# The low half of each leaf pair moved from GpSimd to VectorE

**Trace summary.** The page is one execution under the profiler, slowest core; times in us unless marked ns, Lnnn a source line. Parts: engine busy times, 40 slices in busy tenths (PEclk is TensorE's granted clock), DMA queues, the critical chain, the costliest instruction groups (busy, mean ns, idle before and its releaser), DMA issues.

```text
span 279.1 us, 3722 instructions
## 1 busy us (share of the span) xinstructions
PE 254.8 (91%) x1160; PEld 197.1 (71%) x1176; DVE 175.4 (63%) x381; ACT 191.4 (69%) x291; POOL 200.4 (72%) x157
## 2 busy tenths in 40 slices
PE   7899369899999899899998999899989999999994
PEld 2578358677777688678775778678767777778762
DVE  3987274986667456755766556754766656666563
ACT  2298243989769568796479568777587767677871
POOL 2489922499767977877696868787767887876780
PEclk9799859999999999999999999999999999999999
DMA  7900000000000000000000000000010001001001
GB/s 222 372 0 4 0 0 0 0 4 0 0 1 2 0 0 0 2 1 0 0 0 0 0 0 0 0 0 0 2 39 0 0 2 38 0 0 40 0 0 38
DMA packets 5197, 5.35 MB, mean 19 GB/s; under 512 B 384, under 2 KB 4672, under 8 KB 4928
## 3 DMA queue, kind: packets, MB, share of 16 engines
q1 hardware_dynamic: 4672, 4.78, 5.0%
q10 hardware_dynamic: 512, 0.40, 0.5%
HBM read 4.14 MB, written 1.05 MB: 19 GB/s over the span
## 4 chain that ended last, share of the span: by engine, by line
PE 49%; POOL 23%; DVE 10%; issue 9%; ACT 3%; DMA 2%; another core or an unknown queue 1%; POOLq 1%; SPq 0%; DVEq 0%
PE ps L910 18%; POOL al L331 11%; PE ps L872 6%; PE ps L874 6%; PE ps L873 6%; POOL mask L291 4%; PE ps L906 3%; POOL factor L286 3%; POOL brs L324 2%; DVE side L667 2%; DMA xs<-in_x 2%; PE ps L787 2%; DVE stats L560 2%; ACT ah L479 1%; DVE dec L659 1%
## 5 line engine op out<-in xcount | busy, mean ns | idle before, releaser
L331 POOL TENSOR_TENSOR al<-act_buf,ah 128x1024 fp32r<-128x1024 f32 x63 | 150.3, 2398 | 47.1 <-ACT ah L479 46.8
L465 ACT ACTIVATE act_buf<-ps,col_sb 128x512 f32<-128x512 f32 x64 | 43.5, 686 | 57.9 <-PE ps L906 36.0
L479 ACT CAST ah<-act_buf 128x1024 fp32r<-128x1024 f32 x63 | 66.2, 1051 | 2.1
L872 PE MATMUL ps<-xh,win_lo 128*128 128x512 f32 (+1 forms) x128 | 57.7, 451 | 0.0
L910 PE MATMUL ps<-ah,wout_lo 128*128 128x512 f32 x128 | 51.9, 406 | 0.0
L910 PE MATMUL ps<-ah,wout_hi 128*128 128x512 f32 x128 | 50.6, 395 | 0.0
L873 PE MATMUL ps<-xl,win_hi 128*128 128x512 f32 (+1 forms) x128 | 50.5, 395 | 0.0
L874 PE MATMUL ps<-xh,win_hi 128*128 128x512 f32 (+1 forms) x128 | 50.5, 395 | 0.0
L684 DVE SCALAR_TENSOR_TENSOR act_buf<-ps,col_sb,side 128x512 f32<-128x512 f32 x64 | 45.1, 747 | 3.1 <-DVE side L674 2.2
L910 PE MATMUL ps<-al,wout_hi 128*128 128x512 f32 x128 | 40.9, 399 | 3.8 <-POOL al L331 3.8
L659 DVE TENSOR_SCALAR dec<-ps,col_sb 128x512 bf16<-128x512 f32 x32 | 24.0, 749 | 25.4 <-PE ps L874 21.2
(11 more groups left out here) (108 smaller groups left out, 307.7 us busy)
## 6 DMA issues: line engine op xcount, KB each, us to landing
xs<-in_x SPq DMA_DIRECT2D x4, 256.0 KB, 4.7
act_buf<-in_w_in SPq DMA_DIRECT2D x1, 1024.0 KB, 7.4
act_buf<-in_w_out SPq DMA_DIRECT2D x1, 1024.0 KB, 9.3
out_tokens<-xs SPq DMA_DIRECT2D x3, 256.0 KB, 2.3
bits<-in_bits_c SPq DMA_DIRECT2D x1, 576.0 KB, 10.2
sq_sb<-in_squares ACTq DMA_DIRECT2D x1, 256.0 KB, 4.4
out_tokens<-xs SPq DMA_DIRECT2D x2, 128.0 KB, 1.9
qk_sb<-in_q_k ACTq DMA_DIRECT2D x1, 64.0 KB, 3.4
```

Of the source, the lines that this page charges most:

```text
L331: nc.gpsimd.tensor_tensor(al[:, a, :, :], act_buf[:, a, :, :], ah[:, a, :, :].bitcast(F32), ALU.subtract).then_inc(low_ready, 1)
L465: nc.scalar.activation(act_buf[:, t % ABUF, j, :], ps[j][:], ACT.Silu, bias=bias[:, 4 * q + j:4 * q + j + 1]).then_inc(inner_acts, 1)
L479: nc.scalar.copy(ah[:, a, :, :], act_buf[:, a, :, :]).then_inc(high_ready, 1)
L872: nc.tensor.matmul(bank, lo, rhi, start=start, stop=False)
```

**Old kernel.**

| view | reading |
|---|---|
| busy, whole span | PE 254.8 (91%), DVE 175.4 (63%), ACT 191.4 (69%), POOL 200.4 us (72%) |
| low halves on GpSimd | 63 of 2398 ns, 150.3 us; idle ahead of them 46.8 us until ScalarE's cast |
| TensorE waiting for a low half | 3.8 us on matmuls, 6.0 us on weight loads |
| chain that ended last | PE 49%, POOL 23%, DVE 10%, issue 9%, ACT 3% |
| a mixing round, 142 to 173 us | PE 29.26, DVE 19.62, ACT 22.32, POOL 24.04 of 31 us |
| storing rounds, 206 to 260 us | PE 53.73, DVE 33.57, ACT 40.11, POOL 39.88 of 54 us |
| in a mixing round besides | statistics 0.87 us (twice), four normalising steps 1.65 us (twice) |

**Reference program.**

```python
def ffn(oldx, W_in, b_in, W_out):        # 8 trees of depth 7, 255 nodes each
    logits = x @ W_in.T + b_in
    decisions = (logits > 0)
    acts = silu(logits)
    for d in range(7):                   # walk down: one node a level stays active
        current = left or right child of current, by decisions
        dmap = dmap + one_hot(current)
    return (acts * dmap) @ W_out.T
x = x + attn_a(layernorm(x))
x = x + ffn(layernorm(x))
x = x + attn_b(layernorm(x))
x = x + ffn(layernorm(x))
```

**Modification.** The semaphore of all low halves is split into one for the inner and one for the leaf pairs. GpSimd keeps the inner low halves. VectorE forms the leaf ones: that of a unit is issued behind the next unit's decision and ahead of its right side. The last leaf pair was on VectorE before and stays as it was.

```diff
@@ gpsimd @@
             def low(i, t):
                 s, a = STEPS * i + t, t % ABUF
                 pool.wait_ge(high_ready, s + 1)
                 nc.gpsimd.tensor_tensor(al[:, a, :, :], act_buf[:, a, :, :], ah[:, a, :, :].bitcast(F32),
-                                        ALU.subtract).then_inc(low_ready, 1)
+                                        ALU.subtract).then_inc(inner_low, 1)
...
-                if not (isinstance(i, int) and i == ROUNDS - 1 and q == UNITS - 1):
-                    low(i, 2 * q + 1)
@@ scalar, silu_inner @@
-                wait(act, low_ready, STEPS * i + t - ABUF + 1)
+                wait(act, inner_low, n - 1)
@@ vector, leaves @@
-                wait(dve, low_ready, STEPS * i + t - ABUF + 1)
+                wait(dve, leaf_low, n - 1)
@@ vector @@
+            def low(i, t):
+
+                s, a = STEPS * i + t, t % ABUF
+                dve.wait_ge(high_ready, s + 1)
+                nc.vector.tensor_tensor(al[:, a, :, :], act_buf[:, a, :, :], ah[:, a, :, :].bitcast(F32),
+                                        ALU.subtract).then_inc(leaf_low, 1)
...
                 decide(i, q)
+                if q:
+                    low(i, 2 * q - 1)
+                elif not (isinstance(i, int) and i == 0):
+                    low(i - 1, STEPS - 1)
@@ tensor, outputs @@
-                pe.wait_ge(low_ready, s + 1)
+                pe.wait_ge(*((inner_low, leaf_low)[t % 2], UNITS * i + t // 2 + 1))
```

More of the change, by code:

```diff
@@ L211, in hybrid_kernel @@
         high_ready = sem("high_ready")
-        low_ready = sem("low_ready")
+        inner_low = sem("inner_low")
+        leaf_low = sem("leaf_low")
         acts_used = sem("acts_used")
```

**After the run.** Run time went up by 9.1%.

The changed kernel takes 305.14 us, median of four runs, against 279.98 us for the kernel before on the same chip: a ratio of 1.0911, 95% interval 1.0857 to 1.0965. That is 25 us slower.

The account below looks back on a forecast made before the run. TensorE set the storing period of 6.04 us; the change was to put a ring of about 6.9 us in its place. Terms of +8, +11, about +2 and -2 us were stated as about +18, giving 297 us, range 286 to 306.

Parts of the forecast that it names:

- a ring through VectorE's program order: Leaf subtraction ahead of the next right side waits for a cast behind that unit's right side; storing sum about 6.9 us.
- The storing units: Storing rounds: about 6.9 us a unit against TensorE's 6.04, about +8 us over ten units.
- The exclusion: VectorE's two-tile fp32 subtraction and a GpSimd operation seem to exclude each other; GpSimd ends about 0.3 us behind the leaf cast.
- The mixing rounds and the attention round: Statistics and normalisation lengthen the mixing ring: about +3 us a round, +11 us over four; attention round about 2 us more.
- The tail: End of the kernel, waiting for two low halves in a row: the change gives back 2 us.
- The sum: Whole kernel: all terms together stated as about +18 us, for 297 us.
- The strongest counter-case: Leaf cast early, VectorE seldom waits, TensorE sets the mixing rounds too: about 272 us; any faster result was given 0.06.

**Why the prediction was right, and where it missed.**

**The main cause is a ring through VectorE's program order, and it was predicted.** VectorE runs its instructions in the order of the program. Placed ahead of the next unit's right side, the subtraction of the leaf low half made that right side wait for ScalarE's leaf cast, which comes behind the unit's own right side, left side, inner SiLU, inner cast and leaf SiLU. In the last storing unit the right side began 0.43 us after the start of the penalty matmuls that it waits for in the kernel before (266.57 to 267.00), and 3.01 us after it in the changed kernel (286.51 to 289.52), directly behind the subtraction. In an ordinary storing unit the changed kernel's trace has 5.34 us from the right side to the subtraction and 1.42 from there to the next right side, 6.76 us, where TensorE needs 6.04. The result was 305.14 us against 279.98. With the same subtraction on VectorE, only issued behind the left side, the unit was back at 6.04 us and the kernel took 279.55 us. With the wait kept in its place but the subtraction given back to GpSimd, it took 280.90: neither the work nor the wait costs more than 0.7 us by itself, their sum around the ring does.

**The storing units: right.** The prediction summed the ring to about 6.9 us, and to +8 us in all, for ten units. Measured were 6.76 in an ordinary unit, 0.72 us longer than before, and +8.6 us over the storing stage, of which the first unit, with work of the last mixing round in it, has 1.2. Its 1.2 us for the subtraction, scaled from a longer one, was measured as 1.21 to 1.23 us wherever GpSimd was not in the way. The Trainium skill, page VectorE: DVE Perf Modes, section on the TRN2 errata, gives (N+151)/0.96 ns for an fp32 addition of two tensors, which for 1024 columns would be an estimate of 1.224 us. The trace agrees with that figure, for a subtraction.

**The exclusion: right, and rightly called an addition.** The prediction read from one slow mask step that a subtraction of two fp32 tiles on VectorE and a GpSimd operation exclude each other, and put about 0.3 us a unit on it. In the changed kernel the subtraction took 1.48 to 1.50 us in the storing units where GpSimd's was still running; one that began 0.41 us before GpSimd's end took 0.28 us more than the 1.22 that it takes alone. With GpSimd's inner subtraction cut to four of 512 columns of each half it took 1.23, the unit 6.50 us, and the kernel 300.10 us. The Trainium skill, page SBUF — State Buffer, section Who interferes with whom, says that a VectorE instruction with two SBUF inputs contends with a GpSimd instruction that reads SBUF. The trace agrees for the subtraction.

**The mixing rounds and the attention round: right in kind, a little short.** About +3 us a round and +11 us in all were predicted for the mixing rounds, for the statistics and the normalisation that lie on the ring as well. The four rounds got 12.6 us longer, 3.15 us each. The chain through one of them (142.89 to 177.18 us in the changed kernel) does hold statistics, 0.89 and 0.79 us, and a normalisation, 1.55 us; it runs around the ring for two of the four units and mostly through TensorE's matmuls for the other two. The attention round was put at about +2 us and got 2.85 us longer.

**The tail: wrong.** The prediction gave 2 us back at the end, because the kernel before, as it read the trace, waits there for two low halves in a row. From the last right side to the end it became 1.7 us longer, 13.78 us against 12.10. The lines on which this hangs, before and then after:

```profile
270.36 2.37 POOL L331 TENSOR_TENSOR al<-act_buf,ah 128x1024 fp32r<-128x1024 f32 x1 [1.26 <-ACT ah L479]
272.78 0.73 PE L910 MATMUL ps<-al,wout_hi 128*128 128x512 f32 x2 [1.17 <-POOL al L331]
```
```profile
292.86 2.38 POOL L333 TENSOR_TENSOR al<-act_buf,ah 128x1024 fp32r<-128x1024 f32 x1 [4.34 <-ACT ah L479]
295.29 1.22 PE L921 MATMUL ps<-al,wout_hi 128*128 128x512 f32 x2 [0.38 <-POOL al L333]
```

Before, GpSimd had already been idle for 1.26 us when the last inner cast released its subtraction, so there was no queue of two to shorten; TensorE waits for this one subtraction, and the change leaves it on GpSimd. From the last right side to its end takes 5.73 us before and 5.72 after, and 5.74 us where VectorE subtracted behind the left side and the whole tail took 12.12: nothing is given back even with the ring open. The 1.7 us more lie behind that point. From there to the copy of the result TensorE runs the same eight matmuls, in 2.22 us before, at a granted clock of 1.00, and in 3.87 us after, at 0.50; the last section shows how the clock fell.

**The sum.** The four terms, +8, +11, +2 and -2 us, add up to 19, not to the 18 that the prediction states. The error of almost 4 us in the tail, 1.6 us in the mixing rounds and 0.9 in the attention round are most of the 8 us between the predicted 297 and the measured 305.14, which lies only just inside the stated range of 286 to 306.

**The strongest counter-case was too good.** It allowed for 272 us if VectorE seldom had to wait, from about 1.7 us a mixing round of TensorE's idle time and the tail. In the kernel with the subtraction behind the left side VectorE does seldom wait, and a mixing round took 30.59 us (143.06 to 173.65) against 30.88, the whole kernel 0.3% less. TensorE's waits did not go away with GpSimd's load: there its output matmuls wait 3.7 us for VectorE's low halves and 1.2 for GpSimd's, where they had waited 3.8 us for GpSimd's alone.

**What to carry to other kernels.**

Before an operation is moved to an engine with room, walk from its wait back to the instruction that it is put ahead of. If the awaited result depends on that instruction's last turn, a ring is closed, and its length is a plain sum of durations that can be read from the trace before. In the storing units here it cost what exceeded the period of TensorE, the engine that led before: 6.76 us against 6.04. VectorE was idle for 37% of the span before the change and still had no room for 1.2 us at a place where the wait is late; two instructions further on the same subtraction cost nothing that could be measured.

**What the runs showed of the hardware.**

TensorE's clock fell in the tail of the changed kernel. From the windows after: us, busy time of PE, PEld, DVE, ACT and POOL with counts, the granted clock, DMA share, GB/s.

```profile
290.00:291.00 1.00, 0.69 (x3) 0.21 (x2) 0.94 (x2) 0.00 (x0) 0.00 (x0) 1.00 0.00 0
291.00:292.00 1.00, 0.00 (x0) 0.00 (x0) 0.98 (x2) 0.95 (x2) 0.00 (x0) 1.00 0.00 0
292.00:293.00 1.00, 0.17 (x1) 0.17 (x2) 0.43 (x1) 1.00 (x2) 0.14 (x1) 0.91 0.00 0
293.00:294.00 1.00, 1.00 (x3) 0.81 (x4) 0.01 (x1) 0.97 (x3) 1.00 (x1) 0.50 0.00 0
294.00:298.50 4.50, 4.12 (x11) 2.67 (x9) 2.38 (x2) 1.11 (x2) 1.23 (x1) 0.50 0.00 0
```

TensorE was fully busy to 290.69 us, waited 2.14 us for the last inner cast, and came back at a granted clock of 0.50, the 1.2 GHz level. The last matmuls start 0.43 us apart there (297.16, 297.59, 298.01), against 0.23 us in the tail before (273.58, 273.82, 274.05), where the granted clock was 1.00. In the kernel with GpSimd's subtraction cut short, TensorE waited 1.97 us for the same cast, and the clock stayed at 1.00 through it. The lower clock accounts for 1.65 us of the tail's 1.7: that much longer is the stretch of the eight last output matmuls, 295.24 to 299.11 us against 272.73 to 274.95, and what comes ahead of it and behind it in the tail is as long as before, within 0.05 us. This is read from the two traces; no run changed the clock alone.
